# A decoder trunk on one core: another fixed order of the same steps on every engine

## The chip, the cores and the metric

The kernel runs on one NeuronCore of a Trainium2 chip. Its five engines (TensorE, called PE in the rows, VectorE or DVE, ScalarE or ACT, GpSimd or POOL, SyncE or SP) each carry out their own list of instructions in order and wait for one another on semaphores. The metric is the device time of one execution in microseconds (us), the median of several runs.

## The reference

Everything is float32. `x` is 2 x 1024 tokens of 256 features. Four transformer layers, a cross attention over 77 context tokens and a routed block of 128 chosen tokens follow one another, each with a residual and a layer norm. Cut to what matters:

```python
for i in range(4):                      # the layers
    Q, K = elu(x @ Wq[i] + bq[i]) + 1, elu(x @ Wk[i] + bk[i]) + 1
    v = x @ Wv[i] + bv[i]
    KV, Ksum = einsum('nsh,nsh->nh', K, v), K.sum(axis=1)   # over all 1024 tokens
    V = Q * KV / (Q * Ksum + 1e-6)
    x1 = ln(gelu(gelu(V @ Wo[i] + bo[i])) + x)
    x = ln(gelu(gelu(x1 @ W1[i] + b1[i]) @ W2[i] + b2[i]) + x1)
x = layernorm(x_in + x)
x = layernorm(x + cross_attention(x, ctx))   # 16 heads of 16, 77 keys
x = layernorm(x + routed_block(x))           # top 128 tokens of each batch
```

## The kernel before

The activations lie transposed (features on the partitions, tokens along the row) and are cut into 4 tiles of 512 tokens; tiles 0 and 1 are one batch element, 2 and 3 the other. A step is a small group of instructions, written `name:Lt` with the layer L and the tile t (in the cross stage `c.name:tn` with the tile and a number). One after the other, a tile in a layer goes through:

- `xh`, `xl`: split of x into a rounded part (ACT) and the rest (DVE). `K0 K1 V0 V1 Q0 Q1` on TensorE are the projections, two halves of the features each, 6 matmuls of 128x512 a step (lines 872 to 874: rest times weight, part times rest of the weight, part times weight).
- `kexp`, `qexp` (ACT) and `k`, `q`, `v` (DVE) make K, Q and their sums over the tile; `sums:L1` and `sums:L3` add the sums of a pair of tiles, so no tile of a pair can go on before both have their K and v. `vexp` (ACT) and `vdiv` (DVE) make V.
- `O0 O1` on TensorE (line 896), `go` (ACT, two gelus), `r1` (DVE: residual, then the sum of the two halves in RS), `mean1` (TensorE, line 900, a matmul with a matrix of 1/256), `xc1` (DVE, line 679), `sq1` (ACT), `ss1` (DVE, line 685), `var1` (TensorE, line 903), `rstd1` (ACT), `y1` (DVE), and the split `x1h`, `x1l`.
- `U0` to `U7` on TensorE (x1 times W1), `h0` to `h3` on ACT (gelu of two of them) and on DVE (the split into hh and hl, lines 720 and 722), `D0` to `D3` on TensorE (times W2, 12 matmuls each), `gd` (ACT), then `r2 mean2 xc2 sq2 ss2 var2 rstd2 y2` as above, which end in the x of the next layer.
- `wk wv wq w1a w1b w2` on ACT and DVE split the weights of a layer when their DMA has landed.

The cross stage does two layer norms and, for 32 units of 128 tokens and 128 features, scores (`c.s`, TensorE), maximum and subtraction (`c.sub`, DVE), `c.exp` (ACT), transposes (`c.t`, TensorE, and `c.pt`, ACT), then `c.den`, `c.pv`, `c.o` on TensorE. Its preparation (`c.kp c.vp c.bp c.rep c.kb c.vb c.ob`) and its first norms stand among the steps of layer 3.

What order the steps have on an engine is written out by hand in four tables, `PE_ORDER`, `ACT_ORDER`, `DVE_ORDER` and `POOL_ORDER`; each engine walks through its own. `BANKS` gives the PSUM bank of every TensorE step that opens one, in the order of `PE_ORDER`; before a step writes, TensorE waits until the last user of that bank is read (`bank_free`). All buffers have one or two copies, and the waits for them are worked out from the step alone, not from the order. Two things hang on an order without standing in it. ScalarE holds one set of functions at a time: line 585 loads the other whenever the next step wants it (exp and ln for `kexp qexp vexp rstd c.exp c.dinv`; gelu for `go gd h`; squares and copies take either). And the DMAs of weights are issued by SP in one fixed list, in which each waits for its own condition and all behind it wait too; the small constants of the cross stage stand behind the load of WO for layer 3, which waits for the last O step of layer 2:

```python
def load_wo(L):
    if L:
        after(sp, "o_mm", L * TILES - 1)
...
if L + 1 == LAYERS:
    for w in "kvq":
        sp.wait_ge(s_wl[w], LAYERS)
    sp.dma_start(cT[:, :, :], ...).then_inc(s_load, 16)
    sp.dma_start(cvec[:, :, :]...).then_inc(s_load, 16)
```

`c.ob:00` (DVE, line 762) waits for both of these (`s_load` at 32). The routed block comes last, behind a barrier, with an order of its own.

Of the kernel before, what the change touches and what calls it, by code (L numbers as in the profile page):

```python
# [34 lines left out]
def steps_of(text):  # L35
# [13 lines left out]
    U0:03 var2:01 U1:03 D3:02 U2:03 U3:03 U4:03 D0:03 mean2:02 U5:03 K0:11 K1:11 U6:03 V0:11 V1:11 D1:03 U7:03
    D2:03 var2:02 D3:03 O0:10 O1:10 Q0:11 Q1:11 mean2:03 mean1:10 var1:10 var2:03 K0:12 K1:12 V0:12 V1:12 O0:11  # L50
    O1:11 Q0:12 Q1:12 U0:10 U1:10 U2:10 U3:10 U4:10 U5:10 mean1:11 U6:10 D0:10 U7:10 var1:11 D1:10 K0:13 K1:13
    V0:13 V1:13 D2:10 Q0:13 D3:10 U0:11 U1:11 O0:12 O1:12 U2:11 mean2:10 U3:11 U4:11 mean1:12 U5:11 D0:11 U6:11
    var1:12 D1:11 U7:11 D2:11 Q1:13 D3:11 U0:12 U1:12 var2:10 U2:12 mean2:11 U3:12 U4:12 O0:13 U5:12 U6:12 O1:13
    D0:12 var2:11 D1:12 mean1:13 K0:20 K1:20 D2:12 U7:12 V0:20 var1:13 K0:21 V1:20 D3:12 K1:21 V0:21 V1:21
    mean2:12 Q0:20 Q1:20 U0:13 U1:13 U2:13 U3:13 U4:13 U5:13 U6:13 U7:13 D0:13 var2:12 D1:13 O0:20 D2:13 O1:20
    D3:13 Q0:21 mean1:20 Q1:21 K0:22 K1:22 var1:20 mean2:13 V0:22 V1:22 Q0:22 Q1:22 var2:13 O0:21 O1:21 U0:20
    U1:20 U2:20 U3:20 U4:20 U5:20 mean1:21 D0:20 U6:20 U7:20 D1:20 var1:21 K0:23 K1:23 V0:23 V1:23 D2:20 Q0:23
    D3:20 U0:21 U1:21 O0:22 O1:22 U2:21 U3:21 U4:21 mean1:22 U5:21 mean2:20 D0:21 var1:22 D1:21 U6:21 U7:21
    var2:20 D2:21 Q1:23 D3:21 U0:22 U1:22 U2:22 U3:22 mean2:21 U4:22 D0:22 O0:23 U5:22 O1:23 U6:22 U7:22 D1:22
    mean1:23 K0:30 var2:21 K1:30 V0:30 V1:30 D2:22 var1:23 D3:22 Q0:30 V0:31 K0:31 K1:31 V1:31 mean2:22 Q1:30  # L60
    U0:23 U1:23 U2:23 U3:23 U4:23 U5:23 U6:23 U7:23 D0:23 var2:22 D1:23 O0:30 D2:23 O1:30 D3:23 Q0:31 mean1:30
    Q1:31 K0:32 V0:32 var1:30 mean2:23 V1:32 K1:32 Q0:32 Q1:32 var2:23 c.kp:00 O0:31 O1:31 c.kp:01 c.bp:00 U0:30
    U1:30 U2:30 mean1:31 U3:30 U4:30 U5:30 D0:30 var1:31 V0:33 V1:33 K0:33 K1:33 U6:30 U7:30 D1:30 Q0:33 D2:30
    U0:31 U1:31 U2:31 O0:32 O1:32 U3:31 U4:31 D3:30 mean1:32 U5:31 U6:31 U7:31 D0:31 var1:32 D1:31 mean2:30
    D2:31 Q1:33 D3:31 U0:32 U1:32 U2:32 U3:32 U4:32 U5:32 O0:33 O1:33 D0:32 U6:32 mean1:33 var2:30 U7:32
    mean2:31 D1:32 c.vp:00 D2:32 var1:33 D3:32 c.vp:01 c.vp:02 c.vp:03 c.vp:04 c.mean0:00 mean2:32 U0:33 U1:33
    U2:33 c.var0:00 U3:33 U4:33 U5:33 var2:31 D0:33 U6:33 var2:32 D1:33 U7:33 D2:33 c.q:00 c.mean0:10 D3:33
    c.q:01 c.vp:10 c.vp:11 c.mean0:20 mean2:33 c.var0:10 c.vp:12 c.vp:13 c.vp:14 c.var0:20 c.s:00 c.s:01 c.s:02
    c.q:10 var2:33 c.fifth:00 c.t:00 c.s:03 c.s:04 c.t:01 c.t:02 c.q:11 c.s:05 c.t:03 c.s:06 c.den:00 c.fifth:01
    c.t:04 c.t:05 c.pv:00 c.s:07 c.mean0:30 c.s:10 c.t:06 c.q:20 c.t:07 c.s:11 c.s:12 c.var0:30 c.fifth:10  # L70
    c.t:10 c.den:01 c.pv:01 c.t:11 c.s:13 c.t:12 c.q:21 c.q:30 c.s:14 c.s:15 c.t:13 c.q:31 c.fifth:11 c.t:14
    c.den:10 c.t:15 c.s:16 c.pv:10 c.s:17 c.t:16 c.o:00 c.s:20 c.o:01 c.t:17 c.s:21 c.fifth:20 c.t:20 c.s:22
    c.den:11 c.s:23 c.t:21 c.mean1:00 c.pv:11 c.s:24 c.t:22 c.t:23 c.s:25 c.var1:00 c.s:26 c.den:20 c.fifth:21
# [4 lines left out]
    """)
ACT_ORDER = steps_of("""
    xh:00 wv:00 wk:00 wq:00 xh:01 kexp:00 w1a:00 w1b:00 kexp:01 qexp:00 xh:02 xh:03 w2:00 vexp:00 qexp:01 go:00  # L80
    vexp:01 kexp:02 sq1:00 wk:10 go:01 rstd1:00 qexp:02 kexp:03 x1h:00 sq1:01 wv:10 qexp:03 wq:10 rstd1:01 h0:00
    h1:00 h2:00 vexp:02 vexp:03 h3:00 x1h:01 go:02 gd:00 go:03 sq1:02 h0:01 rstd1:02 h1:01 sq2:00 h2:01 h3:01
    x1h:02 sq1:03 rstd2:00 rstd1:03 h0:02 h1:02 xh:10 h2:02 kexp:10 gd:01 h3:02 x1h:03 qexp:10 sq2:01 rstd2:01
    h0:03 gd:02 xh:11 w1a:10 h1:03 h2:03 sq2:02 kexp:11 h3:03 vexp:10 rstd2:02 w1b:10 gd:03 go:10 xh:12 qexp:11
    sq2:03 sq1:10 w2:10 vexp:11 rstd1:10 rstd2:03 kexp:12 x1h:10 go:11 xh:13 qexp:12 h0:10 h1:10 h2:10 sq1:11
    h3:10 rstd1:11 kexp:13 wk:20 x1h:11 wv:20 vexp:12 gd:10 h0:11 go:12 h1:11 sq2:10 h2:11 sq1:12 rstd1:12 h3:11
    x1h:12 qexp:13 wq:20 gd:11 vexp:13 rstd2:10 h0:12 h1:12 sq2:11 xh:20 go:13 h2:12 rstd2:11 kexp:20 sq1:13
    xh:21 h3:12 rstd1:13 gd:12 kexp:21 x1h:13 sq2:12 qexp:20 h0:13 h1:13 w1a:20 h2:13 h3:13 vexp:20 rstd2:12
    w1b:20 go:20 xh:22 gd:13 w2:20 sq1:20 qexp:21 rstd1:20 sq2:13 kexp:22 vexp:21 rstd2:13 x1h:20 qexp:22 go:21
    h0:20 h1:20 xh:23 h2:20 sq1:21 h3:20 rstd1:21 kexp:23 wk:30 x1h:21 wv:30 vexp:22 gd:20 h0:21 go:22 h1:21  # L90
    h2:21 sq1:22 sq2:20 rstd1:22 h3:21 x1h:22 rstd2:20 qexp:23 wq:30 gd:21 h0:22 vexp:23 h1:22 sq2:21 xh:30
    h2:22 go:23 h3:22 rstd2:21 sq1:23 kexp:30 xh:31 rstd1:23 gd:22 x1h:23 kexp:31 sq2:22 qexp:30 h0:23 w1a:30
    h1:23 h2:23 h3:23 vexp:30 rstd2:22 w1b:30 go:30 xh:32 gd:23 w2:30 sq1:30 qexp:31 rstd1:30 sq2:23 kexp:32
    vexp:31 rstd2:23 x1h:30 qexp:32 c.kp:00 go:31 xh:33 c.kp:01 h0:30 h1:30 sq1:31 h2:30 rstd1:31 kexp:33 h3:30
# [1518 lines left out]
```

## Time and profile before

| | |
|---|---|
| median of 3 runs | 965.6 us (962.2 to 966.05) |
| the profiled execution, whole | 961.01 us |
| its span | 959.3 us |
| mean granted TensorE clock | 0.947 of full speed |
| TensorE matmuls busy | 859.4 us, 90% |
| DVE, ACT busy | 708.3 us (74%), 615.4 us (64%) |
| table loads of ScalarE in the three tables' steps | 76 |

The span is what the profiler saw between the first and the last instruction; 1.7 us lie around it. The layers take the span up to about 660 us, the cross stage up to about 798 us, and the routed block the rest.

### The profile page before, as it was taken

The page shows a single profiled execution, that of the slowest core. Times are in us where ns is not written, and L with a number is a line of the kernel's source. Part 1 is how long each engine was busy: PE and PEld are TensorE (multiplying, and loading weights), DVE is VectorE, ACT ScalarE, POOL GpSimd, SP SyncE. Part 2 cuts the span into 40 slices and gives each one's busy share as a digit, 9 for nine tenths or more (in the row PEclk, how much of TensorE's full clock was granted, in tenths as well). Part 3 has the DMA queues.
Part 4 walks back from the last instruction along what each step waited for, and adds up shares of the span by engine and source line. Part 5 has one row for each costly group of instructions (what it writes and reads, how often), then busy time and mean ns, then how long its engine had stood idle before and what let it go on. Part 6 is the DMA issues. An engine that isn't in the chain of part 4 may idle for free. (4 is left out here: it accounts for less than half of the span.)

```text
span 959.3 us, 10351 instructions
## 1 busy us (share of the span) xinstructions
PE 859.4 (90%) x3540; PEld 586.2 (61%) x3540; DVE 708.3 (74%) x1035; ACT 615.4 (64%) x803; POOL 37.4 (4%) x46
## 2 busy tenths in 40 slices
...
DMA packets 10362, 23.94 MB, mean 25 GB/s; under 512 B 1182, under 2 KB 2120, under 8 KB 9544
## 3 DMA queue, kind: packets, MB, share of 16 engines
...
q8 instruction: 30, 0.49, 0.2%
...
## 5 line engine op out<-in xcount | busy, mean ns | idle before, releaser
L872 PE MATMUL bank<-x1l,W1h 128*128 128x512 f32 x256 | 111.9, 437 | 1.6 <-DVE x1l L710 1.5
L872 PE MATMUL bank<-hl,W2h 128*128 128x512 f32 x256 | 111.8, 437 | 0.0
L505 ACT ACTIVATE HF<-bank,allvec 128x512 f32<-128x512 f32 x128 | 82.6, 686 | 41.7 <-PE bank L874 31.0
L873 PE MATMUL bank<-x1h,W1l 128*128 128x512 f32 x256 | 101.6, 397 | 0.0
L874 PE MATMUL bank<-x1h,W1h 128*128 128x512 f32 x256 | 101.5, 397 | 0.0
L873 PE MATMUL bank<-hh,W2l 128*128 128x512 f32 x256 | 101.2, 395 | 0.0
L874 PE MATMUL bank<-hh,W2h 128*128 128x512 f32 x256 | 101.1, 395 | 0.0
L872 PE MATMUL bank<-xl,WAh 128*128 128x512 f32 x192 | 85.9, 447 | 16.9 <-DVE WAl L609 11.0
L585 ACT ACT_TABLE_LOAD x76 | 97.5, 1283 | 1.3
L722 DVE TENSOR_TENSOR hl<-HF,hh 128x1024 fp32r<-128x1024 f32 x64 | 79.4, 1241 | 2.2
L873 PE MATMUL bank<-xh,WAl 128*128 128x512 f32 x192 | 77.1, 402 | 0.0
L874 PE MATMUL bank<-xh,WAh 128*128 128x512 f32 x192 | 76.9, 401 | 0.0
L720 DVE CAST hh<-HF 128x1024 fp32r<-128x1024 f32 x64 | 44.2, 690 | 32.2 <-PE bank L874 21.2
L896 PE MATMUL bank<-V,WO 128*128 128x512 f32 x128 | 58.4, 594 | 5.1 <-DVE Ek L629 2.9
L872 PEld LDWEIGHTS bank<-x1l,W1h 128*128 128x128 f32 x256 | 48.4, 189 | 20.6 <-issue 7.9
L872 PEld LDWEIGHTS bank<-hl,W2h 128*128 128x128 f32 x256 | 48.0, 188 | 17.4 <-issue 6.4
L873 PEld LDWEIGHTS bank<-hh,W2l 128*128 128x128 f32 x256 | 48.1, 188 | 16.6 <-issue 6.2
L873 PEld LDWEIGHTS bank<-x1h,W1l 128*128 128x128 f32 x256 | 48.4, 189 | 15.9 <-issue 5.7
L872 PEld LDWEIGHTS bank<-xl,WAh 128*128 128x128 f32 x192 | 37.0, 193 | 32.5 <-DVE WAl L609 11.0
L874 PEld LDWEIGHTS bank<-x1h,W1h 128*128 128x128 f32 x256 | 48.3, 189 | 11.8
L874 PEld LDWEIGHTS bank<-hh,W2h 128*128 128x128 f32 x256 | 48.0, 188 | 11.6
L679 DVE TENSOR_TENSOR R<-R,bank 128x1024 f32<-128x1024 f32 x32 | 39.0, 1218 | 10.2 <-PE bank L900 9.6
...
## 6 DMA issues: line engine op xcount, KB each, us to landing
...
```

The source lines that it names most:

```text
L505: act.activation(HF[:, j % 2, f % 2], slot(f"U{f}", L, t), ACT.Gelu_apprx_tanh, bias=col(L, "b1", f)).then_inc(S["h"], 1)
L585: act.preload_act_table_set(need)
L679: dve.tensor_tensor(r, r, slot(f"mean{k}", L, t)[:, None, :].to_broadcast([P, KC, TW]), ALU.subtract).then_inc(S[f"xc{k}"], 1)
L720: dve.tensor_copy(hh[:, pair], HF[:, j % 2]).then_inc(S["hh"], 1)
L722: dve.tensor_tensor(hl[:, pair], HF[:, j % 2], hh[:, pair].bitcast(F32), ALU.subtract).then_inc(S["hl"], 1)
L872: pe.matmul(out, wh, l, start=start, stop=False)
L873: pe.matmul(out, wl, h, start=False, stop=False)
L874: return pe.matmul(out, wh, h, start=False, stop=stop)
L896: mm = pe.matmul(out, WO[:, k, cols], V[:, t % 2, k], start=(k == 0), stop=(k == KC - 1))
```

## The change

The four order tables and `BANKS` are replaced by others. The steps in each table are the same ones, each as often as before (517 on TensorE, 370 on ACT, 406 on DVE, 16 on POOL); the functions that carry them out, all buffers, the DMAs and the routed block are untouched. A line of two of the tables and one of the banks:

```diff
 PE_ORDER = steps_of("""
-    K0:00 K1:00 K0:01 V0:00 V1:00 K1:01 V0:01 V1:01 Q0:00 Q1:00 Q0:01 Q1:01 V0:02 K0:02 O0:00 O1:00 V1:02 K1:02
...
+    K0:00 K1:00 K0:01 K1:01 V0:00 Q0:00 Q1:00 V1:00 V0:01 Q0:01 V1:01 Q1:01 K0:02 K1:02 Q0:02 V0:02 V1:02 Q1:02
...
 POOL_ORDER = steps_of("""
-    c.rs0:00 c.ss0:00 c.rs0:10 c.rs0:20 c.ss0:10 c.ss0:20 c.rs0:30 c.ss0:30 c.rs1:00 c.ss1:00 c.rs1:10 c.ss1:10
+    c.rs0:00 c.ss0:00 c.rs0:10 c.ss0:10 c.rs0:20 c.ss0:20 c.rs0:30 c.ss0:30 c.rs1:00 c.ss1:00 c.rs1:10 c.ss1:10
...
 BANKS = [int(c) for c in """
-    01234501342501342345 67513520131204675121 40101454012346545401 23045042035460120345 40214014565010450123
...
+    01234501415067451061 52102301245613721340 12301001023450123655 01523016545401023450 12123456121451514156
```

What that does on the engines is seen at three places. The changed file has one line more, so a line number is one higher in it.

**TensorE, where layer 1 begins.** Before, these rows follow the projections Q of tile 1; RS1 and SS1 are the sums of the first norm (`mean1:10`, `var1:10`), RS2 and SS2 those of the second (`mean2:03`, `var2:03`), and the row behind them is `K0:12`:

```order
L873 MATMUL bank<-xh_84,WAl_71 128x512
L874 MATMUL bank<-xh_84,WAh_70 128x512
L900 MATMUL bank<-RS2_99,ones_inv 128x512
L900 MATMUL bank<-RS1_98,ones_inv 128x512
L903 MATMUL bank<-SS1_102,ones_inv 128x512
L903 MATMUL bank<-SS2_103,ones_inv 128x512
L872 MATMUL bank<-xl_85,WAh_70 128x512
```

Now `mean1:10` stands between `D1:03` and `U4:03` of the layer before (rows with W2, then rows with W1):

```order
L873 MATMUL bank<-hl_113,W2h_75 128x512
L874 MATMUL bank<-hh_112,W2l_76 128x512
L875 MATMUL bank<-hh_112,W2h_75 128x512
L901 MATMUL bank<-RS1_98,ones_inv 128x512
L873 MATMUL bank<-x1l_110,W1h_73 128x512
L874 MATMUL bank<-x1h_109,W1l_74 128x512
L875 MATMUL bank<-x1h_109,W1h_73 128x512
```

Steps of tile 3 of layer 0 (`U4` to `U7`, `D2`) have moved in between `mean1:10` and `var1:10`, and `D3:03` and `K`, `V` of tile 2 stand between `var1:10` and the U steps.

**VectorE, around `c.ob:00`, late in layer 2.** Before, the copy that fills c_OB stands behind the split `xl:30` and ahead of `h2:22` and of `r1:23`:

```order
L609 TENSOR_TENSOR WAl_71<-stgA_68,WAh_70 128x512
L720 CAST hh_112<-HF_111 128x1024
L722 TENSOR_TENSOR hl_113<-HF_111,hh_112 128x1024
L685 TENSOR_TENSOR SS2_103<-SQ2_101 128x512
L612 TENSOR_TENSOR xl_85<-XF,xh_84 128x1024
L762 COPY c_OB_117<-rowmask 128x640
L720 CAST hh_112<-HF_111 128x1024
L722 TENSOR_TENSOR hl_113<-HF_111,hh_112 128x1024
L668 TENSOR_TENSOR R1_96<-R1_96,XF 128x1024
L674 TENSOR_TENSOR RS1_98<-R1_96 128x512
```

Now it stands behind the last step of `y2:20` and ahead of `xc1:22` and `h2:21`:

```order
L610 TENSOR_TENSOR WAl_71<-stgA_68,WAh_70 128x512
L662 TENSOR_SCALAR V_95<-V_95,nkv_94 128x512 x2
L669 TENSOR_TENSOR R1_96<-R1_96,XF 128x1024
L675 TENSOR_TENSOR RS1_98<-R1_96 128x512
L693 SCALAR_TENSOR_TENSOR Y22_107<-bank,Y22_107 128x512
L696 SCALAR_TENSOR_TENSOR Y02_105<-Y22_107,Y02_105 128x512
L699 TENSOR_TENSOR R2_97<-R2_97,Y02_105 128x1024
L707 TENSOR_SCALAR XF<-R2_97,minus_ln2_s_83,allvec_77 128x512 x2
L763 COPY c_OB_117<-rowmask 128x640
L680 TENSOR_TENSOR R1_96<-R1_96,bank 128x1024
L721 CAST hh_112<-HF_111 128x1024
L723 TENSOR_TENSOR hl_113<-HF_111,hh_112 128x1024
```

The copy and its wait moved by about one tile's share of steps towards the start, relative to the work of tiles 1 to 3.

**ScalarE, in layer 2, from `gd:20` on.** Before, two sets of functions are loaded in twelve rows:

```order
L585 ACT_TABLE_LOAD
L512 ACTIVATE R2_97<-bank,allvec_77 128x512 x2
L505 ACTIVATE HF_111<-bank,allvec_77 128x512 x2
L474 ACTIVATE R1_96<-bank,allvec_77 128x512 x2
L477 ACTIVATE R1_96<-R1_96 128x1024
L505 ACTIVATE HF_111<-bank,allvec_77 128x512 x4
L482 ACTIVATE SQ1_100<-R1_96 128x1024
L482 ACTIVATE SQ2_101<-R2_97 128x1024
L585 ACT_TABLE_LOAD
L488 ACTIVATE Y01_104<-bank,consts 128x512
L490 ACTIVATE Y01_104<-Y01_104 128x512
L492 ACTIVATE Y21_106<-Y01_104 128x512
```

Now there are four, because `vexp:22` and `vexp:23` stand between the gelus:

```order
L586 ACT_TABLE_LOAD
L513 ACTIVATE R2_97<-bank,allvec_77 128x512 x2
L506 ACTIVATE HF_111<-bank,allvec_77 128x512 x2
L586 ACT_TABLE_LOAD
L466 ACTIVATE V_95<-Q_88,kscale_92 128x512 x2
L469 ACTIVATE V_95<-V_95 128x1024
L586 ACT_TABLE_LOAD
L506 ACTIVATE HF_111<-bank,allvec_77 128x512 x2
L483 ACTIVATE SQ2_101<-R2_97 128x1024
L586 ACT_TABLE_LOAD
L466 ACTIVATE V_95<-Q_88,kscale_92 128x512 x2
L469 ACTIVATE V_95<-V_95 128x1024
```

Over the whole table the switches go from 76 to 92: 15, 21, 16, 22 in the four layers and 2 in the cross stage before, 21, 20, 24, 24 and 3 now.

## Rows read from the trace of the kernel before

**Rows 1.** The page, part 1: busy time, share, instructions of each engine

```profile
PE 859.4 (90%) x3540; PEld 586.2 (61%) x3540; DVE 708.3 (74%) x1035; ACT 615.4 (64%) x803; POOL 37.4 (4%) x46
```

**Rows 2.** Busy time by stretch: PE, PEld, DVE, ACT, POOL, then granted clock

```profile
80.00:660.00 580.00, 562.39 (x2191) 411.05 (x2190) 473.58 (x667) 433.65 (x540) 5.67 (x3) 0.99 0.06 20
180.00:220.00 40.00, 34.63 (x115) 22.20 (x114) 34.37 (x47) 37.54 (x45) 0.00 (x0) 0.91 0.15 53
```

**Rows 3.** TensorE in order of time: start, duration, line, count

```profile
20.02 0.39 PE L874 MATMUL bank<-xh,WAh 128*128 128x512 f32 x1
...
29.12 0.40 PE L874 MATMUL bank<-xh,WAh 128*128 128x512 f32 x1
...
35.88 3.67 PE L896 MATMUL bank<-V,WO 128*128 128x512 f32 x8
```

**Rows 4.** TensorE in order of time, where it waited (in brackets) or restarted

```profile
11.03 0.80 PE L872 MATMUL bank<-xl,WAh 128*128 128x512 f32 x1 [11.03 <-DVE WAl L609]
...
32.80 0.47 PE L872 MATMUL bank<-xl,WAh 128*128 128x512 f32 x1 [3.28 <-DVE xl L612]
...
61.10 0.50 PE L872 MATMUL bank<-xl,WAh 128*128 128x512 f32 x1 [2.48 <-DVE R L679]
...
75.77 0.41 PE L872 MATMUL bank<-hl,W2h 128*128 128x512 f32 x1
...
193.30 1.10 PE L900 MATMUL bank<-RS,ones_inv 128*128 128x512 f32 x2 [0.56 <-DVE RS L674]
...
200.31 3.75 PE L903 MATMUL bank<-SS,ones_inv 128*128 128x512 f32 x4 [4.05 <-DVE SS L685]
...
216.36 0.39 PE L872 MATMUL bank<-x1l,W1h 128*128 128x512 f32 x1
...
366.19 3.67 PE L896 MATMUL bank<-V,WO 128*128 128x512 f32 x8 [2.14 <-DVE V L661]
...
457.63 1.80 PE L900 MATMUL bank<-RS,ones_inv 128*128 128x512 f32 x2 [4.63 <-DVE RS L674]
...
527.53 3.70 PE L896 MATMUL bank<-V,WO 128*128 128x512 f32 x8 [2.91 <-DVE Ek L629]
...
629.97 1.10 PE L955 MATMUL bank<-RS,ones_inv 128*128 128x512 f32 x2 [1.94 <-POOL RS L857]
...
672.28 2.85 PE L975 MATMUL bank<-c_KB,c_q 64*128 64x308 f32 x12 [2.05 <-ACT c_q L543]
```

**Rows 5.** All engines in order of time around `c.ob:00`

```profile
445.54 1.88 PE L896 MATMUL bank<-V,WO 128*128 128x512 f32 x4
...
448.32 0.47 SPq L398 DMA_DIRECT2D c_vec<-cvecs  x1
...
453.27 0.49 DVE L762 COPY c_OB<-rowmask 128x640 f32<-128x640 f32 x1 [7.66 <-DMA c_vec<-cvecs]
```

**Rows 6.** ScalarE in order of time, around a table load

```profile
37.08 1.28 ACT L585 ACT_TABLE_LOAD   x1
38.37 0.69 ACT L474 ACTIVATE R<-bank,allvec 128x512 f32<-128x512 f32 x1
```

**Rows 7.** Groups of instructions by line: busy and mean ns, idle before

```profile
L585 ACT ACT_TABLE_LOAD x76 | 97.5, 1283 | 1.3
...
L505 ACT ACTIVATE HF<-bank,allvec 128x512 f32<-128x512 f32 x128 | 82.6, 686 | 41.7 <-PE bank L874 31.0 <-DVE hl L722 10.3
...
L722 DVE TENSOR_TENSOR hl<-HF,hh 128x1024 fp32r<-128x1024 f32 x64 | 79.4, 1241 | 2.2
...
L679 DVE TENSOR_TENSOR R<-R,bank 128x1024 f32<-128x1024 f32 x32 | 39.0, 1218 | 10.2 <-PE bank L900 9.6
...
L674 DVE TENSOR_TENSOR RS<-R 128x512 f32<-128x512 f32 x32 | 24.0, 751 | 1.1
...
L685 DVE TENSOR_TENSOR SS<-SQ 128x512 f32<-128x512 f32 x32 | 21.9, 686 | 1.7 <-ACT SQ L482 1.7
...
L668 DVE TENSOR_TENSOR R<-R,XF 128x1024 f32<-128x1024 f32 x16 | 19.6, 1224 | 13.2 <-ACT R L477 13.2
```

More of the change, by code:

```diff
@@ L49 @@
[L49 to L73, printed above, removed]
@@ new lines @@
+    mean1:20 D3:13 Q0:21 var1:20 K0:22 K1:22 mean2:13 Q1:21 Q0:22 Q1:22 V0:22 V1:22 var2:13 U0:20 U1:20 U2:20
+    O0:21 O1:21 U3:20 U4:20 U5:20 D0:20 U6:20 mean1:21 D1:20 U7:20 D2:20 var1:21 K0:23 K1:23 V0:23 Q0:23 Q1:23
+    V1:23 D3:20 U0:21 U1:21 U2:21 U3:21 U4:21 mean2:20 D0:21 O0:22 O1:22 var2:20 D1:21 O0:23 O1:23 mean1:22
+    U5:21 U6:21 U7:21 D2:21 var1:22 K0:30 K1:30 mean1:23 D3:21 V0:30 V1:30 U0:22 U1:22 U2:22 var1:23 mean2:21
+    D0:22 U3:22 U4:22 U5:22 Q0:30 var2:21 D1:22 Q1:30 D2:22 U6:22 U7:22 K0:31 K1:31 V0:31 D3:22 V1:31 Q0:31
```

151 lines of the change are left out of this document (86 added, 65 removed).

## The prediction

> **What bounds the kernel now.** The page's busy times come first: TensorE is busy for 90% of the span, VectorE for 74%, ScalarE for 64% [rows 1]. The busy time by stretch says the same of the layers: from 80 to 660 us TensorE is busy for 562 of 580 us, VectorE for 474, ScalarE for 434 [rows 2]. So time is lost only where TensorE waits or runs at a low clock, and the next view is TensorE in order of time. It gives prices. Between two rows of line 874 lie 39 matmuls in 29.12 - 20.02 = 9.10 us, 0.233 us each [rows 3]: a K, V, Q or U step (6) is 1.4 us, a D step (12) is 2.8 us. The full float32 matmuls of O are 3.67 us for 8 rows, 0.45 each [rows 3]: an O step (4 rows) is 1.8 us, a mean or a var (2) is 0.9 us. These prices let me set work against time between two rows, which counts low clock as well as waiting.
>
> I do this for each place where TensorE waited [rows 4]:
> (a) From 11.03 to the first D step at 75.77 are 64.7 us. The steps in between are 24 of K, V and Q (33.6), 4 of O (7.2), 4 means and vars (3.6) and 6 of U (8.4), 52.8 us. Lost: 11.9 us, of which 3.3 are one wait for `xl:02`.
> (b) From 192.74 (193.30 less its wait of 0.56) to `U0:10` at 216.36 are 23.6 us for 4 means and vars (3.6), 6 of K, V, Q (8.4) and 2 of O (3.6), 15.6 us. Lost: 8.0. The waits are for RS and SS of line 685, one behind the other, and the clock of this stretch falls to 0.91 on average [rows 2]; the two vars at 200.31 take 3.75 us for 1.8 of work, so they run at about the lower of the two levels, 1.2 GHz, after the gaps.
> (c) 2.1 us before 366.19. (d) 4.6 us before 457.63, and the mean behind it takes 1.80 instead of 0.9, the same low clock; I count 6.5, with 1 us for the K step that follows it. (e) 2.9 us before 527.53. (f) 1.9 before 629.97, a wait for POOL. (g) 2.05 before 672.28, where the scores begin.
> Together 11.9 + 8.0 + 2.1 + 6.5 + 2.9 + 1.9 + 2.05 = 35.4 us lost on TensorE. That is all that an order can give back there; the routed block behind it is a chain with an order of its own.
>
> **What the new order does to each.** No step is added, so TensorE's work stays. What counts is the cover: TensorE's own work between the end of a step and the start of the step that needs its outcome, against the shortest chain of the other engines in between. From var to the next U the chain is about 9 us, from mean to var it is xc (1.22), the square (about 1.05, as long as other passes of that size) and ss (0.69), 3 us [rows 7]. From the last O to its mean it is half of the gelus and r1 (1.22 + 0.75 [rows 7]), about 3.6.
> (b) Before, `mean1:10` and `var1:10` touch each other, a cover of 0, and `mean2:03` and `var2:03` have 1.8: that is the place at 200 us. The new order puts `U4` to `U7:03`, `Q1:11` and `D2:03` between mean and var, 5.6 + 1.4 + 2.8 = 9.8 us, and 12.0 us between `var1:10` and `U0:10`. I count all 8.0 as gained. In layers 1 to 3 I find no mean to var cover under 4.2 us in the new order.
> (c), (e): the waits for V and for the bank behind `k`. In the new order both pairs of K and v are finished with 8 us or more of other work before their O. Gained: 2.1 + 2.9 = 5.0.
> (a): The wait of 3.3 us goes, since `xh:02` and `xl:02` now stand ahead of `k:01`. But at the first O steps all else has been used up: VectorE then does r1, r1, xc, xc, ss, xl before TensorE can take `K0:03`, 2 x (1.22 + 0.75) + 2 x 1.22 + 0.69 + 1.22 = 8.3 us [rows 7] (xl taken like xc), and TensorE has three short steps, 2.7 us. It idles 5.6 us there, in pieces, against 5.8 in the two longest waits of before (3.28 and 2.48 [rows 4]) and a few short ones. Low clock I take as before. Gained: 1, between -3 (the pieces bring more low clock) and +4.
> (d): This is the wait of `c.ob:00` for its DMA. Before, TensorE's `O1:23` ends at 445.54 + 1.88 = 447.42, SP then issues the loads queued behind it, and the copy of c_OB starts at 453.27, 5.85 us later, with VectorE idle for 7.66 [rows 5] and `r1:23` stuck behind it. The new order doesn't cure it: the copy stands ahead of `xc1:22` and `h2:21`. After `O1:23` TensorE has `mean1:22` and three U steps, 5.1 us, and then `D2:21` needs `h2:21`: 5.85 + 0.5 + 1.22 + 0.69 + 1.24 = 9.5 us after the same moment [rows 5, 7]. That is a new wait of 4.4 us where there were 4.6. SP's queue is what holds it, not VectorE. Gained: 0.2, with the low clock as before; at most 6.5 if TensorE comes there late anyway.
> (f), (g): `mean0:00` of the cross stage now has D0, U4 and U5 of tile 2 as cover for `y1:33` and POOL; and ahead of the first scores stand `vp:14`, `q:00` and `var0:20`, 3.6 us, as long as `gd:33` and `c.q:00` on ScalarE take. Gained: 1.9 + 2.05, about 4.0, between 0 and 4.
> Sum of the gains: 8.0 + 5.0 + 1 + 0.2 + 4.0 = 18.2 us.
>
> **What it costs.** Elsewhere the covers get thinner. From U1 to D0, U3 to D1 and so on the chain is half a gelu pair (0.69), the cast (about as long) and the subtraction 1.24 [rows 7], 2.6 us, or 3.9 with a table load in front. Before, the thinnest such cover is 3.7; now `D2:21` and `D3:30` have 2.8, `D0:22` has 3.2, `D0:32` and `D3:13` 3.7. The deficits with a load add to 1.1 + 1.1 + 0.7 + 0.2 + 0.2 = 3.3; I take 3, between 0 and 4.
> The 16 further table loads cost ScalarE 1.283 us each [rows 7], 20.5 us. In the layers ScalarE works 434 of 580 us [rows 2], and TensorE's waits name it once, at 672.28 [rows 4]. The 15 more that fall in the layers (6 in layer 0, 8 in layer 2, 2 in layer 3, one fewer in layer 1) raise its share from 75% to 78%. Where it runs behind for a stretch, as between `vexp:22` and `go:23`, they reach TensorE. Bounds: 0, and 20.5 if each lies on the path; nearest is the row of the layers with its quarter of idle time, so I take 2.
> A load is followed by the next ACTIVATE 1.29 us after its start (37.08 to 38.37) [rows 6], so it costs its own length and no more.
> The Trainium skill (ScalarE: Activation LUTs, What ACT_TABLE_LOAD costs) adds about 1.38 us of draining to each switch, 2.66 us in all; by it the 16 loads would be 42.6 us of ScalarE instead of 20.5. By that rule ScalarE would reach about 82% in the layers, which would still leave gaps; rows 6 show no such draining.
>
> **The sum.** 961.0 - 18.2 + 3 + 2 = 947.8 us for an execution like the profiled one. The median of the runs shown, 965.6, is 4.6 above that execution, and the lowest of them is 1.2 above it. Half of the 4.6 added: **950 us**.
>
> **The rivals.** About 0.5%, 5 us, is what a measurement of this kernel can tell from no change.
> - Forecast, chance 0.58: 942 to 957, 950 likeliest.
> - The copy's wait also vanishes, and nothing is given back, chance 0.10. TensorE would have to be about 4 us later against SP's list at that place. 961.0 - 18.2 - 6.3 = 936.5, with half the offset 939. Against it: both hang on `O1:23`, which TensorE itself sets.
> - The gains turn into many small waits, chance 0.17. The new order cuts the large covers (24 us from `mean2:10` to its var becomes 9, 24 from `mean2:30` becomes 12) and makes all of them just longer than their chains. If each of the 16 tiles of a layer then loses 0.8 us, it is 13 us, and 947.8 + 13 = 961, no change. For it: VectorE is at 82% in the layers, so its own queue delays each chain. Against it: before, covers of 4.2 from mean to var and 4.2 from O to mean led to no wait that the rows show.
> - Slower than before, chance 0.15: ScalarE becomes the bound through its table loads. 947.8 - 2 + 20.5 = 966.3, with the offset 968.6, and more if it makes TensorE's clock drop as at 200 us. It decides from the point where some 13 us of the 20.5 are on the path. Six of the new loads are in layer 0 and eight in layer 2, and in the sequence `h0:21 vexp:22 h1:21 sq2:20 vexp:23 go:22 rstd2:20 go:23` there are six loads, 7.7 us, in about 22 us of ScalarE, whose outcome TensorE wants for `O0:22`, `O0:23`, `var2:20` and `mean1:22`. That is why it is not rare. The Trainium skill (ScalarE: Activation LUTs, Rules for kernel authors) says to do all functions of one table set before switching; this order goes the other way.
>
> **Range.** The forecast's own range is 942 to 957. To leave out no more than 2 in 10 it must reach to the rivals on both sides: 938 to 966. The bounds of the costs, 961.0 - 18.2 - 6.3 = 936.5 and 966.3 without an offset, agree with that. Faster by over 0.5%: 0.58 + 0.10 and a little of the third, 0.70. Within: 0.15. Slower: 0.15.
>
> **What the profile after would show.** TensorE busy at full clock from 180 to 220 us, without a wait over 1 us where layer 1 begins; if a wait for SS or RS of several us stands there, (b) is wrong. VectorE idle for some us ahead of line 763, SP's issue of c_vec just behind `O1:23`, and a wait of TensorE for hl of 3 to 5 us: (d). Three or four short waits between 43 and 55 us for RS, SS and xl: (a). Table loads 92 and ScalarE busy about 20 us more. The start of the routed block should lie 13 us earlier, and its own 160 us be as long as before. I would be wrong if TensorE's waits for ScalarE's tiles (V, R, Y by way of VectorE) appear all over layers 2 and 3, or if its clock drops more often than at three places.

## The result, and the profile after

| | before | after |
|---|---|---|
| median | 963.9 us (961.11 to 966.05, 4 runs) | 937.42 us (935.31 to 938.67, 4 runs) |
| span of the profiled execution | 959.3 us | 935.5 us |
| mean granted TensorE clock | 0.947 | 0.949 |

The ratio is 0.9725, with a 95% interval of 0.9689 to 0.976: 26.5 us faster. I had forecast 13 between the two profiled executions (961.0 to 947.8), 950 for the median, and a range that ended at 938. The sign was right and the size was half.

The busy times of the page after. TensorE does the same work, ScalarE 20 us more [rows 1]:

```profile
PE 855.5 (91%) x3538; PEld 582.2 (62%) x3540; DVE 707.6 (76%) x1035; ACT 635.5 (68%) x819; POOL 35.6 (4%) x46
```

Busy time by stretch after, in the columns of [rows 2]; the line from 40 to 60 us is the start, 400 to 440 us the place of `D2:21`:

```profile
40.00:60.00 20.00, 14.81 (x31) 6.97 (x30) 14.90 (x16) 13.62 (x16) 0.00 (x0) 0.74 0.17 53
80.00:660.00 580.00, 575.99 (x2262) 418.75 (x2261) 491.30 (x693) 468.27 (x577) 8.94 (x6) 1.00 0.06 20
180.00:220.00 40.00, 40.00 (x158) 29.27 (x157) 36.81 (x48) 34.40 (x44) 0.00 (x0) 1.00 0.11 35
400.00:440.00 40.00, 36.93 (x129) 24.97 (x128) 30.61 (x42) 32.59 (x40) 0.00 (x0) 0.96 0.04 11
```

TensorE after, in order of time, where it waited; it answers to [rows 4]. The rows without a bracket, at 74.13 and 642.08, are the first matmuls of `D0:00` and `D3:33`; the last one is `c.o:30`, the last projection but one of the cross stage:

```profile
11.00 0.76 PE L873 MATMUL bank<-xl,WAh 128*128 128x512 f32 x1 [11.00 <-DVE xl L613]
...
46.62 1.10 PE L901 MATMUL bank<-RS,ones_inv 128*128 128x512 f32 x2 [2.03 <-DVE RS L675]
48.86 2.04 PE L901 MATMUL bank<-RS,ones_inv 128*128 128x512 f32 x2 [1.15 <-DVE RS L675]
52.91 2.05 PE L904 MATMUL bank<-SS,ones_inv 128*128 128x512 f32 x2 [2.01 <-DVE SS L686]
...
74.13 0.39 PE L873 MATMUL bank<-hl,W2h 128*128 128x512 f32 x1
...
420.05 0.77 PE L873 MATMUL bank<-hl,W2h 128*128 128x512 f32 x1 [3.03 <-DVE hl L723]
...
616.23 0.47 PE L873 MATMUL bank<-hl,W2h 128*128 128x512 f32 x1 [0.17 <-DVE hl L723]
...
642.08 0.47 PE L873 MATMUL bank<-hl,W2h 128*128 128x512 f32 x1
...
652.79 1.53 PE L987 MATMUL bank<-ident,c_Pb 128*128 128x128 f32 x10 [0.57 <-DVE c_Pb L803]
...
754.88 3.67 PE L967 MATMUL bank<-c_Cx,c_W 128*128 128x512 f32 x8 [0.87 <-DVE c_Cx L817]
```

The reader is to see how little is left. Between 80 and 640 us there is one wait of note, 3.03 us; [rows 4] show six in the same stretch. The 40 us from 180 are full. The two last rows with a bracket are the only waits from `D3:33` up to and with `c.o:30`.

To say where the 23.8 us between the two profiled spans come from, I cut both at two steps that each has, `D0:00` and `D3:33`, and take TensorE's work between them off by the prices of the prediction; what is left is called lost. The order of after has 2.8 us more of work ahead of `D3:33` (four `c.vp` steps, `c.mean0:20` and `c.var0:10`, less `c.q:00`).

| stretch | lost before | lost after | gained | forecast |
|---|---|---|---|---|
| to `D0:00` (75.77, 74.13) | 11.9 | 10.3 | 1.6 | 1 |
| to `D3:33` (656.11, 642.08) | 580.3 - 561.1 = 19.2 | 567.9 - 563.9 = 4.0 | 15.2 | 13.2 + 1.9 - 5 = 10.1 |
| to the end of the span | 303.2 left | 293.4 left, with 2.8 less to do | 7.0 | 2.05 |

So the forecast missed 5 us in the layers, which is what it charged for costs, and 5 us in the cross stage. The experiments go to these two and to term (d), whose mechanism came out differently. They ran at different times, on different chips, beside their own runs of before, so across them the ratios are compared; each carries about 0.3% (3 us) either way.

### The profile page after: what moved, and what is told of

It reads as the page before. It is cut to its first block and busy times, and to the rows that moved or that the text cites. A ratio compares the mean times of both kernels' runs of the same rounds, so it can differ in the third digit from the quotient of the medians.

```text
span 935.5 us, 10366 instructions
## 1 busy us (share of the span) xinstructions
PE 855.5 (91%) x3538; PEld 582.2 (62%) x3540; DVE 707.6 (76%) x1035; ACT 635.5 (68%) x819; POOL 35.6 (4%) x46
## 5 line engine op out<-in xcount | busy, mean ns | idle before, releaser
L873 PE MATMUL bank<-xl,WAh 128*128 128x512 f32 x192 | 82.9, 432 | 11.0 <-DVE xl L613 11.0
L873 PEld LDWEIGHTS bank<-hl,W2h 128*128 128x128 f32 x256 | 48.4, 189 | 23.0 <-issue 12.6
L874 PEld LDWEIGHTS bank<-hh,W2l 128*128 128x128 f32 x256 | 48.5, 190 | 15.2 <-issue 4.8
L721 DVE CAST hh<-HF 128x1024 fp32r<-128x1024 f32 x64 | 44.3, 691 | 11.4 <-ACT HF L506 10.1
L873 PEld LDWEIGHTS bank<-xl,WAh 128*128 128x128 f32 x192 | 36.7, 191 | 23.8 <-issue 14.9
L483 ACT ACTIVATE SQ<-R 128x1024 f32<-128x1024 f32 x32 | 33.9, 1059 | 24.2 <-DVE R L680 22.3
```

The costliest lines, as they stand in the source:

```text
L483: act.activation(SQ[k][:, :, :], R[k][:, t % 2], ACT.Square).then_inc(S[f"sq{k}"], 1)
L721: dve.tensor_copy(hh[:, pair], HF[:, j % 2]).then_inc(S["hh"], 1)
L873: pe.matmul(out, wh, l, start=start, stop=False)
L874: pe.matmul(out, wl, h, start=False, stop=False)
```

## The experiments

Line numbers differ by a few between these kernels, since their tables break differently.

### Which stretch of the order gives what

Three kernels are joined from both orders: on every engine the first order up to a moment of its own trace, then the steps that are left in the other order. TensorE's table around the three joins, in the sequence of the texts below; a line with a minus is the first order as it would have gone on:

```diff
-U5:13 U6:13 U7:13 D0:13 var2:12 D1:13 O0:20 D2:13 O1:20 D3:13 Q0:21 mean1:20
+U5:13 U6:13 U7:13 D0:13 var2:12 D1:13 O0:20 O1:20 D2:13 mean1:20 D3:13 Q0:21
...
-K1:33 U6:30 U7:30 D1:30 Q0:33 D2:30 U0:31 U1:31 U2:31 O0:32 O1:32 U3:31
+K1:33 U6:30 U7:30 D1:30 Q0:33 D2:30 D3:30 Q1:33 mean2:30 U0:31 U1:31 U2:31
...
-U0:32 U1:32 U2:32 U3:32 mean2:31 D0:32 U4:32 U5:32 c.mean0:00 D1:32
+U0:32 U1:32 U2:32 U3:32 U4:32 U5:32 D0:32 U6:32 U7:32 mean2:31 D1:32
```

> The order of before up to O0:20 (340 us), the order of after behind it. Theory L (losses are local and add up): up to that step the order of before loses 18.6 us on TensorE and that of after 9.4, so this kernel is 9.2 us slower than after, 945 to 948 us, about 17 us faster than before. Rival C (the gain is made in one place at the end, where VectorE comes into the cross stage with less queued): within 2 us of after, 936 to 939 us.

> The order of before up to U0:31 (561 us), the order of after behind it. Theory L: the order of before has lost 29.3 us by then, that of after 13.0, so 16.3 us slower than after, 952 to 955 us; the stretch from there to the end of the scores loses little (1 to 3 us), as in after. Rival C: 937 to 941 us. A second rival, that the last stretch loses time whatever its order since VectorE arrives late there: 960 to 964 us.

> The order of after up to U3:32 (592 us), the order of before behind it: the end of layer 3 and the cross stage as before. Theory L: the 8.3 us that before lost more between D3:33 and c.o:30 come back, less the 1.7 us that after lost more in the tail, so 6 to 9 us slower than after, 943 to 946 us. Rival (those 8.3 us were VectorE's backlog from the layers, not the order of the end): within 2 us of after.

Measured: 949.92, 954.49 and 946.94 us, beside 960.54 for before on the same chip; ratios 0.9885 (0.9855 to 0.9915), 0.9927 (0.9898 to 0.9956) and 0.9854 (0.9824 to 0.9885). Against 0.9725 for after they are 15, 19 and 12 us slower by the ratios, where I expected 9, 16 and 6 to 9; with 3 us of doubt on each ratio the excess of 3 to 6 us is not sure. The profiled spans, 948.1, 955.3 and 945.2 us against 935.5, make it 13, 20 and 10. By either count the rivals by which the gain is made in one place fall: each stretch carries its own. Where the spans differ is seen by cutting the traces at the same steps:

| kernel | `D0:00` begins | lost to `D3:33` | left behind it |
|---|---|---|---|
| before | 75.77 | 19.2 | 303.2 |
| after | 74.13 | 4.0 | 293.4 |
| layers 0, 1 as before | 77.36 | 13.7 | 293.2 |
| layers 0 to 2 as before | 77.96 | 21.6 | 291.8 |
| end as before | 73.78 | 7.3 | 303.0 |

The start is not the same in two executions of the same order: it varies by 2 us. Layers 0 and 1 in the order of before lose 9.7 us more than after behind `D0:00`, and 3.2 us lie ahead of it. The kernel with layers 0 to 2 as before has a wait at its join, at `mean2:30`, which neither order has there; TensorE of it in order of time:

```profile
570.47 1.10 PE L898 MATMUL bank<-RS,ones_inv 128*128 128x512 f32 x2 [2.39 <-DVE RS L672]
```

The one with the end as before has the wait for POOL of term (f) again, 2.75 us at 614.59. The last column belongs to the order of the end alone: 303 us with the old, 292 to 293 with the new (which has 2.8 us less to do there), whatever stands ahead of it.

It is so down to single waits. TensorE in order of time with the end as before, from `D3:33` on:

```profile
642.23 0.79 PE L870 MATMUL bank<-hl,W2h 128*128 128x512 f32 x1
...
658.40 3.45 PE L973 MATMUL bank<-c_KB,c_q 64*128 64x308 f32 x12 [2.05 <-ACT c_q L541]
...
667.80 1.31 PE L984 MATMUL bank<-ident,c_Pb 128*128 128x128 f32 x10 [1.22 <-DVE c_Pb L800]
...
673.01 0.79 PE L973 MATMUL bank<-c_KB,c_q 64*128 64x308 f32 x4 [0.76 <-DVE c_Pb L800]
...
766.10 3.67 PE L964 MATMUL bank<-c_Cx,c_W 128*128 128x512 f32 x8 [0.96 <-DVE c_Cx L814]
```

And TensorE of before in order of time, the same two steps:

```profile
656.11 0.79 PE L872 MATMUL bank<-hl,W2h 128*128 128x512 f32 x1
...
779.99 3.67 PE L966 MATMUL bank<-c_Cx,c_W 128*128 128x512 f32 x8 [0.96 <-DVE c_Cx L816]
```

From `D3:33` to `c.o:30` are 766.10 - 642.23 = 123.87 us with the end as before, and 779.99 - 656.11 = 123.88 in before. In after (754.88 - 642.08) and in the kernel with layers 0 to 2 as before it is 112.80. Of the 11.1 us between them 2.8 are work that stands elsewhere now, so the new order gains 8.3 here, and gives back 1.3 behind `c.o:30`. The wait of 2.05 is the one of [rows 4], to the hundredth; I had priced the whole place by it. Behind it stand waits of 1.22 and 0.76 for VectorE, and slow matmuls: the 12 of the row at 658.40 take 3.45 us, with a granted clock of 0.91 from 655 to 675 us, where the 8 of the same kind in after, at 648.62, take 1.31 at full clock.

### VectorE at the entry of the cross stage

Why is the end faster? VectorE before, in order of time, the last row of `r2:33` and the first of `c.sub:00`:

```profile
662.53 1.64 DVE L674 TENSOR_TENSOR RS<-R 128x512 f32<-128x512 f32 x1
...
673.84 0.80 DVE L799 TENSOR_REDUCE c_mx<-bank 128x8 f32<-128x616 f32 x1
```

And after:

```profile
648.57 0.69 DVE L675 TENSOR_TENSOR RS<-R 128x512 f32<-128x512 f32 x1
649.51 0.80 DVE L800 TENSOR_REDUCE c_mx<-bank 128x8 f32<-128x616 f32 x1 [0.26 <-PE bank L976]
```

After `r2:33`, before has 9.7 us of VectorE's steps and waits ahead of the first `c.sub:00` (664.17 to 673.84); after has 0.3 (649.26 to 649.51), since the new order has done the last `c.vb` steps, `c.xc0:20` and `c.norm0:10` by then and leaves `xc2:33` and `ss2:33` for later. To test whether this is what counts, ten more copies stand ahead of `c.sub:00`:

```diff
         for step, a, b in DVE_ORDER:
+            if (step, a, b) == ("c.sub", 0, 0):
+                for i in range(10):
+                    dve.wait_ge(s_ob, i + 1)
+                    dve.tensor_copy(OB[:, :, :, :].rearrange("p i h d -> p (i h) d"),
+                                    rowmask[:, :, :].rearrange("p i h -> p (i h)")[:, :, None]
+                                    .to_broadcast([P, KB5 * HC, HD])).then_inc(s_ob, 1)
```

> After, with ten further copies into c_OB on VectorE ahead of c.sub:00, each about 0.5 us and each waiting for the one before, 5 to 6 us in all: VectorE enters the scores that much later, with nothing else moved. Theory V (the 8.3 us between D3:33 and c.o:30 come from how much VectorE still has ahead of the scores): TensorE loses 4 to 6 us there, in waits for c_Pb, ratio to before 0.977 to 0.980. Rival (TensorE's own order of the scores and norms made the gain and VectorE has idle time to spare): under 2 us.

VectorE of that kernel in order of time, the padding and the step behind it:

```profile
648.46 5.24 DVE L826 COPY c_OB<-rowmask 128x640 f32<-128x640 f32 x10
653.62 0.79 DVE L797 TENSOR_REDUCE c_mx<-bank 128x8 f32<-128x616 f32 x1
```

TensorE of that kernel in order of time, from `D3:33`:

```profile
641.36 0.47 PE L876 MATMUL bank<-hl,W2h 128*128 128x512 f32 x1
...
655.34 1.40 PE L979 MATMUL bank<-c_KB,c_q 64*128 64x308 f32 x4 [4.35 <-DVE c_Pb L800]
...
759.54 3.67 PE L970 MATMUL bank<-c_Cx,c_W 128*128 128x512 f32 x8 [0.87 <-DVE c_Cx L814]
```

Here `D3:33` to `c.o:30` takes 118.18 us, 5.4 more than after, for 5.24 us of copies. The ratio is 0.981 (0.9779 to 0.984), where after has 0.9725: 8 us by the ratios, 5 by the medians (942.35 and 937.42). Theory V holds in the trace: a delay of VectorE at this place reached TensorE in full. That before's own backlog is the whole of the 8.3 us is not shown: ScalarE's `c.q:00` also stood late there, behind `c.sq0:20` and `sq2:33`, which wait for VectorE in turn.

### What further table loads cost

```diff
                 table = need
+            if step == "x1h":
+                act.preload_act_table_set(table)
```

> After, with one further table load of ScalarE (of the set it holds already) ahead of each of the 16 steps x1h, so 108 loads instead of 92 and 20.5 us more of ScalarE in the layers. Theory H (ScalarE's idle time hides them, the 2 us that I charged for 16 loads were too much): 0 to 1.5 us slower than after, waits of TensorE in the layers stay under 0.5 us each. Theory P (they lie on the path, the rival that was to make the kernel slower): 13 to 20 us slower than after, 950 to 958 us.

> The same with three further loads at each x1h, 140 in all, 61.6 us more of ScalarE: its busy share from 80 us to the end of the layers would go from 81% to about 92%. Theory H: idle time is used up here, each x1h is 3.8 us late and x1l and the U steps with it; 10 to 35 us slower than after, with waits of TensorE for x1l or R. Theory P: 45 to 62 us slower.

> The kernel before with the same 16 further table loads ahead of x1h, 92 loads instead of 76, as many as after has of its own. In after they cost 5 us. Theory G (a load costs a fixed share of its length, about a quarter): 4 to 6 us slower than before, ratio 1.004 to 1.007. Theory S (what counts is the place: in the order of before, mean to var and var to U leave large covers outside of three places): 0 to 2 us, ratio 0.999 to 1.003. The rival that was on record (ScalarE's path) would make it 13 us or more, ratio over 1.013.

The edit shown puts one load ahead of each `x1h`, of the set that ScalarE holds already. The second kernel has three such lines, but its trace shows 16 further loads and not 48, so it counts as a repeat of the first, and what 48 would cost is open. Measured: ratios of 0.98 (0.9771 to 0.983) and 0.9786 (0.975 to 0.9822), 6 to 7 us above after; before with the loads 1.0049 (1.0027 to 1.0072), 5 us above before. The groups of ScalarE in the first of them:

```profile
L583 ACT ACT_TABLE_LOAD x92 | 118.0, 1283 | 1.6
L586 ACT ACT_TABLE_LOAD x16 | 20.5, 1283 | 0.3
```

TensorE of it in order of time. After has none of the first three waits:

```profile
127.50 0.48 PE L872 MATMUL bank<-xl,WAh 128*128 128x512 f32 x1 [0.68 <-DVE xl L612]
...
287.58 0.50 PE L872 MATMUL bank<-x1l,W1h 128*128 128x512 f32 x1 [0.73 <-ACT HF L503]
...
310.59 0.50 PE L872 MATMUL bank<-xl,WAh 128*128 128x512 f32 x1 [0.89 <-DVE Q L633]
...
424.50 0.47 PE L872 MATMUL bank<-hl,W2h 128*128 128x512 f32 x1 [2.59 <-DVE hl L722]
```

Between `D0:00` and `D3:33` the added 20.5 us cost after 8.7 - 4.0 = 4.7 us (3.4 in the repeat) and before 23.2 - 19.2 = 4.0. Theory H, that they are hidden, falls; so does the rival on record, that they lie on the path. About a fifth of a load's length reaches TensorE when it is laid ahead of `x1h`, in either order (theory G, a little under its quarter). By that measure my 2 us for 16 loads was too little, and yet it was too much as a forecast: no kernel takes the change's own loads out alone, but the trace of after shows hardly a wait that they could have caused, but for one place.

### That place: `D2:21`

ScalarE after, in order of time, ahead of it:

```profile
405.35 1.28 ACT L586 ACT_TABLE_LOAD   x1
406.64 1.27 ACT L475 ACTIVATE R<-bank,allvec 128x512 f32<-128x512 f32 x2
...
409.02 1.28 ACT L586 ACT_TABLE_LOAD   x1
410.31 0.69 ACT L489 ACTIVATE Y<-bank,consts 128x512 f32<-128x512 f32 x1
```

VectorE after, in order of time, from the first row of `y2:20` on:

```profile
412.35 0.69 DVE L693 SCALAR_TENSOR_TENSOR Y<-bank,Y 128x512 f32<-128x512 f32 x1 [1.37 <-ACT Y L493]
...
416.42 0.49 DVE L763 COPY c_OB<-rowmask 128x640 f32<-128x640 f32 x1 [0.35 <-DMA c_vec<-cvecs]
...
418.68 1.22 DVE L723 TENSOR_TENSOR hl<-HF,hh 128x1024 fp32r<-128x1024 f32 x1
```

SP issued the DMA of c_vec at 413.59, 1.6 us after `O1:23` had ended (411.98), and it landed 2.8 us later. The copy waited for it 0.35 us, where VectorE had idled 7.66 before [rows 5]. VectorE came there late, behind `y2:20`, which waited for `rstd2:20` on ScalarE, and that stands behind the table loads at 405.35 and 409.02; ScalarE has no idle time there from 398.08 to 421.49 us. The copy itself began 4.4 us after `O1:23`, not the 5.85 of before, since the DMA landed sooner; with 5.85 the wait at `D2:21` would have been 3.03 + 1.4 = 4.4 us, as I forecast. So two chains end within 0.35 us of each other at the copy. Four kernels rearrange the place:

```diff
-r1:22 y2:20 c.ob:00 xc1:22 h2:21 ss1:22 h3:21 xl:30 r1:23
+r1:22 y2:20 xc1:22 h2:21 ss1:22 h3:21 xl:30 c.ob:00 r1:23
...
-gd:20 h0:21 vexp:22 h1:21 sq2:20 vexp:23 go:22 rstd2:20 go:23 h2:21
+gd:20 h0:21 h1:21 vexp:22 sq2:20 vexp:23 go:22 rstd2:20 go:23 h2:21
...
-vexp:23 go:22 rstd2:20 go:23
+vexp:23 rstd2:20 go:22 go:23
...
-rstd2:20 go:23 h2:21
+rstd2:20 h2:21 go:23
```

The first two pieces are a kernel each, `t2_ob_late` and `t2_group`. The third, `t3_chain`, has also `y2:20 r1:22 h2:21 xc1:22` on VectorE, the copy behind `xl:30`, and `U5:21 U6:21` ahead of `mean1:22`. The fourth, `t4_h2_early`, has the moved copy, `h2:21` right behind `y2:20`, and `U5:21` ahead of `O0:23`.

> After, with c.ob:00 alone moved on VectorE from behind y2:20 to behind xl:30. The theory on record (SP's list holds the copy, the copy holds h2:21 and TensorE): the wait of 3.03 us for hl at D2:21 and its low clock go, 5 us. Theory A (ScalarE's rstd2:20 is late, the copy and its wait of 0.35 us are only a part): the wait shrinks by 0.35 + 0.49 = 0.84 us, to 2.2 us.

> After, with h1:21 on ScalarE directly behind h0:21, ahead of vexp:22: two table loads fewer, 2.57 us, ahead of rstd2:20. Theory A in its pure form: the wait at D2:21 shrinks by 2.57 us. With the copy left where it is, its DMA lands at 416.4 us, so the copy takes over the wait: the wait at D2:21 shrinks by 0.35 us only, and VectorE idles about 3 us ahead of the copy. If this kernel gains 2.5 us by itself, the copy's DMA is not the second limit.

> After, with the place of D2:21 rearranged: rstd2:20 ahead of go:22 on ScalarE (two table loads fewer), y2:20 ahead of r1:22, h2:21 ahead of xc1:22 and c.ob:00 behind xl:30 on VectorE, U5:21 and U6:21 ahead of mean1:22 on TensorE. Theory A (ScalarE's chain with its loads is what TensorE waited for): the wait of 3.03 us for hl goes to under 0.5 us without one appearing at mean1:22, the clock stays at 1.00 from 400 to 440 us, TensorE reaches D2:22 4 to 5 us earlier than in after, at 450 to 451 us. If c.ob:00 had been the whole cause, this kernel would gain no more than the one with the copy alone moved (2.6 us at D2:22, 452.2 us).

> The same, and in addition U5:21 ahead of O0:23 on TensorE, h2:21 ahead of go:23 on ScalarE and directly behind y2:20 on VectorE: the same number of table loads, but the gelu that D2:21 needs comes first after rstd2:20. Theory A (ScalarE's order is what D2:21 waits for): VectorE's y2:20 ends at 416.1 as before, h2:21 at 418.0 instead of 419.1, so the wait at D2:21 is about 1 us instead of 2.26. Rival, that shortening a chain here only moves the wait on, as in the two rearrangements before: the wait at D2:21 shrinks and one of the same size appears at mean1:22, var1:22, mean1:23 or K0:30.

With the copy moved (one execution, 932.71 us) the wait shrank to 2.26 us, by 0.77. That is theory A to a tenth; the theory on record falls. With `h1:21` moved (one execution, 937.19 us) the wait is 2.34, and TensorE, in order of time, has a new one ahead of `O0:22`:

```profile
403.27 3.70 PE L894 MATMUL bank<-V,WO 128*128 128x512 f32 x8 [1.50 <-DVE R L677]
```

Line 677 is `xc2:20`, whose bank `O0:22` takes over; on VectorE it stands behind `vdiv:22`, and that behind the `vexp:22` that came later. I had left out who waits for the step that is pushed back. The two others likewise. TensorE of `t3_chain` (one execution, 935.14 us), in order of time:

```profile
410.60 3.70 PE L894 MATMUL bank<-V,WO 128*128 128x512 f32 x8 [1.33 <-ACT R L472]
...
425.36 0.47 PE L870 MATMUL bank<-xl,WAh 128*128 128x512 f32 x1 [1.90 <-DVE xl L610]
```

TensorE of `t4_h2_early`, in order of time:

```profile
419.27 0.47 PE L870 MATMUL bank<-hl,W2h 128*128 128x512 f32 x1 [0.89 <-DVE hl L720]
...
425.21 0.47 PE L870 MATMUL bank<-xl,WAh 128*128 128x512 f32 x1 [1.90 <-DVE xl L610]
```

In `t3_chain` the wait for hl is gone (0.04 us), and waits of 1.33 and 1.90 stand in its place; `D2:22` begins at 454.59, where I expected 450 to 451 and after has 454.80. In `t4_h2_early` the wait for hl fell as expected, and one for `xl:30`, which VectorE now reaches later, took its place. Its ratio is 0.973 (0.9708 to 0.9751), that of after. The rival, that a shortened chain only moves the wait on, holds here. That ScalarE's backlog, its loads included, is what the place is short of is read from these traces; no kernel leaves the loads out with all else in place.

> The kernel of after with c.ob:00 alone behind xl:30, timed. In one execution the wait at D2:21 was 2.26 us instead of 3.03, TensorE stood at D2:22 2.6 us earlier and the span was 4.5 us shorter. If 2.7 us of that are of this place, the ratio to before is 0.969 to 0.970, against 0.9725 for after; if the clock does not drop behind the shorter wait in any run, the trace shows D2:21 and K0:30 without low clock again. Rival: the shorter span was chance, ratio 0.972 to 0.973, and the low clock behind D2:21 is back.

The moved copy alone had given a span 4.5 us shorter in one execution. Timed over five, 932.54 to 936.31, the ratio is 0.9728 (0.9703 to 0.9753), no different from after. Its profiled execution has the same wait of 2.26 us, but this time a low clock behind it. TensorE of the first execution, the first two matmuls behind the wait:

```profile
419.06 0.47 PE L870 MATMUL bank<-hl,W2h 128*128 128x512 f32 x1 [2.26 <-DVE hl L720]
419.37 0.39 PE L871 MATMUL bank<-hh,W2l 128*128 128x512 f32 x1
```

And of the second, the first and a later one:

```profile
418.85 0.47 PE L870 MATMUL bank<-hl,W2h 128*128 128x512 f32 x1 [2.26 <-DVE hl L720]
...
421.47 0.63 PE L871 MATMUL bank<-hh,W2l 128*128 128x512 f32 x1
```

A matmul of the same step takes 0.63 us instead of 0.39. The gain of 4 us in one execution was chance for the most part.

### The start, and both together

ScalarE's `xh:03` now stands right behind `vexp:01`, VectorE's `xl:03` right behind `vdiv:01`, and TensorE has:

```diff
-O1:01 mean1:00 mean1:01 var1:00 K0:03 var1:01 K1:03 V0:03 Q0:03 Q1:03 V1:03
+O1:01 K0:03 K1:03 mean1:00 V0:03 mean1:01 Q0:03 var1:00 Q1:03 var1:01 V1:03
```

> After, with only the start changed: xh:03 (ScalarE) and xl:03 (VectorE) moved ahead of go:00 and r1:00, and the six projections of tile 3 on TensorE spread between mean1:00, mean1:01, var1:00 and var1:01 (other banks for nine steps). Theory (the three waits at 46 to 53 us, 5.2 us, are too little work of TensorE at that point, as term (a) says): K0:03 and K1:03 fill 2.8 us, the projections behind each mean 1.4 to 2.8 us; the waits shrink to 1 to 2.5 us in sum, the clock of 40 to 60 us rises from 0.74 to over 0.85, and D0:00 begins 3 to 5 us earlier, at 69 to 71 us. Rival (VectorE's r1, xc, ss are the chain and become later through xl:03): D0:00 within 1 us of 74.1.

It took 938.78 us in one execution. TensorE of it in order of time:

```profile
48.46 1.10 PE L898 MATMUL bank<-RS,ones_inv 128*128 128x512 f32 x2 [0.17 <-DVE RS L672]
...
53.82 1.10 PE L901 MATMUL bank<-SS,ones_inv 128*128 128x512 f32 x2 [0.61 <-DVE SS L683]
...
65.33 0.77 PE L870 MATMUL bank<-x1l,W1h 128*128 128x512 f32 x1 [6.76 <-DVE x1l L708]
...
76.13 0.40 PE L870 MATMUL bank<-hl,W2h 128*128 128x512 f32 x1
```

The theory falls. Of the three waits, 5.2 us, 0.8 are left, and one of 6.76 stands at `U0:00`, which begins at 65.33 where after has it at 65.64. `D0:00` is at 76.13, 2 us later than in the profiled execution of after: from `U0:00` to it are 10.8 us where after takes 8.5 for the same steps, a low clock behind the one long wait. TensorE has done all it can do ahead of `U0:00`; when that begins is set by the chain `r1`, `xc1`, `sq1`, `ss1`, `rstd1`, `y1`, `x1l`, and work moved into its gaps is missing at its end.

> After, with both rearrangements, the start and the place of D2:21, and nothing else. They stand 350 us apart, so their gains should add: 3 to 5 and 4 to 5 us, so 7 to 10 us under after, ratio to before 0.962 to 0.966, about 928 us where before takes 964. If the time saved at the start is only taken up later by another wait, it stays within 5 us of after.

It took 935.76 us (934.82 to 936.54), ratio 0.9738 (0.9712 to 0.9765): no different from after, and 7 to 10 us of gain were expected. None of these kernels beats after beyond the interval.

### Term (d) in the kernel before

```diff
-xl:30 c.ob:00 h2:22 r1:23 h3:22 xc1:23 y2:21 ss1:23 k:30
+xl:30 h2:22 r1:23 h3:22 xc1:23 y2:21 ss1:23 c.ob:00 k:30
```

> Before, with c.ob:00 alone moved on VectorE from behind xl:30 to behind ss1:23. Theory (the copy's wait for its DMA is what held TensorE at 457.63): TensorE's wait of 4.63 us and its low clock go, 6.5 us, so 957 to 959 us, ratio 0.993. Rival (r1:23 or xc1:23 would be late anyway, by ScalarE): a gain of under 2 us and a wait for RS that stays at that place.

Ratio 0.9959 (0.9942 to 0.9975), 2.4 to 5.6 us faster. TensorE of it in order of time, where [rows 4] has 457.63 with its 4.63:

```profile
453.98 1.02 PE L898 MATMUL bank<-RS,ones_inv 128*128 128x512 f32 x2
```

There is no wait, and between `D0:00` and `D3:33` it loses 12.9 us where before lost 19.2. The theory holds for before: the copy was the cause of the wait of 4.63 us and of the low clock behind it, 6.3 us in the two traces. The timed gain, 2.4 to 5.6 us, is smaller; why is open.

## Why the prediction was wrong, step by step

From 950 to 937.4 are 12.6 us. Of these 5 are the costs that I charged in the layers, 5 the cross stage behind `D3:33`, 2 the offset and 0.6 the start.

**(a) The start.** Forecast 1 us, measured 1.6, and the wait of 3.28 gave way to three of 2.03, 1.15 and 2.01, 5.2 us in pieces, where I had 5.6. Over all executions with either start and no loads added `D0:00` lies at 75.8 to 78.0 before and 73.7 to 75.3 after, so it may be 2 to 3.

**(b) Where layer 1 begins.** Forecast 8.0. The loss there went from 8.0 to none, 180 to 220 us are full at full clock. Right, but for a slip: the waits for RS were for line 674, and only that for SS for line 685.

**(c) and (e).** Forecast 5.0; neither wait stands in after. Right.

**(d) The copy.** Forecast 0.2, by a new wait of 4.4 us; there is one of 3.03 us, and by the traces the gain was about 1.3 us. Before lost 6.3 at its place in the traces of the last experiment; after takes 53.5 us from `O0:22` (401.30) to `D2:22` (454.80) for 48.5 of work and loses 5.0. The place and the engine that waits are as I said, the cause is not. "SP's queue is what holds it, not VectorE" failed: VectorE came to the copy only 0.35 us before its DMA had landed, held up by ScalarE, and moving the copy away took 0.8 us off the wait. That a second chain was as long as the first is what I had not looked for.

**The costs.** Forecast 3 us for thin covers and 2 for loads. From `U0:00` to the end of the layers, apart from `D2:21`, TensorE waits twice, for 0.19 us at 78.72 and for 0.17 at 616.23. This step failed, with 5 us: the gains alone, 15.1 us between `D0:00` and `D3:33`, are what was measured, 15.2. It charged a deficit for each cover with a load, though the sum for `D2:21` already held that place's loss, and it took every chain at its full length; `D3:30`, as thin as `D2:21`, waited for nothing.

**(f), (g) The cross stage.** Forecast 1.9 + 2.05. The wait of (f) is gone. Behind `D3:33` the gain was 7.0, not 2.05. The step that failed priced a stretch by its one longest wait. My own way of counting, work against time between two rows, was there to be used, and I had applied it to the layers only: before takes 123.88 us from `D3:33` to `c.o:30`, and the new order shows that 8.3 of them were not needed.

**The offset.** Half of 4.6 us was added for the median. The median after, 937.42, lies 0.2 us above the whole of its profiled execution, 937.23, so it was 2 us too many.

**The rivals.** The one for slower, all 20.5 us of loads on the path, is refuted for both orders: a fifth reaches it. That the gains turn into many small waits did not happen either. The rival by which the copy's wait vanishes and nothing is given back named 939 and came nearest, but half by luck: nothing was given back, yet the wait did not vanish, and the 5 us of the cross stage, which no rival had, stand in its place.

The rule of the Trainium skill that I weighed (ScalarE: Activation LUTs, Rules for kernel authors), to do all functions of one set before switching, points the right way, though the loads added here are of the set already held: 16 of them cost both orders 3.4 to 4.7 us of TensorE's time in the layers. By itself it does not order the kernels; after has 16 more loads than before and is the faster one. For the price of a switch, 1.29 us lie between a load's start at 405.35 and the next ACTIVATE at 406.64, as in [rows 6]. The 2.66 us that the Trainium skill (ScalarE: Activation LUTs, What ACT_TABLE_LOAD costs) gives for a switch to a different set are not seen here.
